# First norm of the later tiles on a transposed copy of x, with its statistics sent through DRAM

**Profiler page.** How to read it: one execution, slowest core, us unless ns; L and a number is a source line. 1 busy time by engine, 2 the same in 40 slices (tenths; PEclk the granted TensorE clock), 3 DMA queues, 4 the chain that set the end, 5 groups by cost and what they waited for, 6 DMA issues and landing times.

```text
span 1686.5 us, 22398 instructions
## 1 busy us (share of the span) xinstructions
PE 1636.5 (97%) x9090; PEld 1324.1 (79%) x9090; DVE 818.4 (49%) x1449; ACT 742.9 (44%) x1136; POOL 119.1 (7%) x120
## 2 busy tenths in 40 slices
PE   4599999999999999999999999999999999999998
PEld 3478888787887878888787887878888787887887
DVE  6663634637255463634637255462644636345331
ACT  5453543535344353543535345353443535345342
POOL 1100101001010100101001010100101001010000
PEclk7699999999999999999999999999999999999999
DMA  7100000000000000000000000000000000000000
GB/s 300 42 1 13 16 12 16 0 16 12 12 16 0 21 7 12 16 9 19 0 16 12 12 16 0 16 12 12 16 1 27 0 16 12 12 17 1 1 13 13
DMA packets 21094, 32.60 MB, mean 19 GB/s; under 512 B 976, under 2 KB 19408, under 8 KB 19536
## 3 DMA queue, kind: packets, MB, share of 16 engines
q1 hardware_dynamic: 21072, 32.30, 5.6%
HBM read 23.91 MB, written 8.39 MB: 19 GB/s over the span
## 4 chain that ended last, share of the span: by engine, by line
PE 86%; DVE 8%; issue 3%; ACT 2%; DMA 0%; POOL 0%; DVEq 0%; SPq 0%; POOLq 0%; ACTq 0%
PE ffn_banks L309 68%; PE att_banks L445 4%; PE att_banks L462 3%; PE att_banks L417 3%; PE att_banks L454 2%; DVE a_lo L607 2%; DVE a_f L602 2%; PE att_banks L410 2%; DVE mx L641 2%; DVE probs L637 1%; PE att_banks L405 1%; PE att_banks L399 1%; PE att_banks L336 1%; DVE stage L595 1%; PE att_banks L434 1%
## 5 line engine op out<-in xcount | busy, mean ns | idle before, releaser
L309 PE MATMUL ffn_banks<-a_hi,h_sb 128*128 128x512 f32 x1024 | 408.6, 399 | 0.0
L309 PE MATMUL ffn_banks<-b_hi,h_sb 128*128 128x512 f32 x1024 | 401.3, 392 | 0.0
L309 PE MATMUL ffn_banks<-a_lo,h_sb 128*128 128x512 f32 x1024 | 400.2, 391 | 0.0
L309 PE MATMUL ffn_banks<-b_lo,h_sb 128*128 128x512 f32 x1024 | 398.6, 389 | 0.0
L506 ACT ACTIVATE a_f<-ffn_banks,vec 128x512 f32<-128x512 f32 x128 | 88.2, 689 | 354.2 <-PE ffn_banks L309 354.2
L613 DVE TENSOR_TENSOR a_lo<-a_f,a_hi 128x512 fp32r<-128x512 f32 x128 | 88.6, 692 | 317.8 <-ACT a_hi L507 317.8
L309 PEld LDWEIGHTS ffn_banks<-a_hi,h_sb 128*128 128x128 f32 x1024 | 192.3, 188 | 46.0 <-issue 6.2
L613 DVE TENSOR_TENSOR b_lo<-b_f,b_hi 128x512 fp32r<-128x512 f32 x128 | 85.8, 690 | 286.1 <-ACT b_hi L507 286.1
L309 PEld LDWEIGHTS ffn_banks<-b_hi,h_sb 128*128 128x128 f32 x1024 | 192.3, 188 | 39.8
L309 PEld LDWEIGHTS ffn_banks<-b_lo,h_sb 128*128 128x128 f32 x1024 | 192.3, 188 | 39.7
L309 PEld LDWEIGHTS ffn_banks<-a_lo,h_sb 128*128 128x128 f32 x1024 | 192.5, 188 | 38.4
(11 more groups left out here) (81 smaller groups left out, 1942.6 us busy)
## 6 DMA issues: line engine op xcount, KB each, us to landing
x_in<-in_x SPq DMA_DIRECT2D x16, 512.0 KB, 3.8
stage<-in_h SPq DMA_DIRECT2D x8, 1024.0 KB, 14.2
out<-out_sb SPq DMA_DIRECT2D x16, 512.0 KB, 2.9
stage<-in_w SPq DMA_DIRECT2D x3, 1024.0 KB, 9.2
ctx_sb<-in_ctx_t SPq DMA_DIRECT2D x16, 154.0 KB, 2.2
w_att_sb<-in_w_att SPq DMA_DIRECT2D x1, 1024.0 KB, 7.2
vec<-in_vectors SPq DMA_DIRECT2D x1, 402.0 KB, 4.5
```

Of the source, the lines that this page charges most:

```text
L309: mm = nc.tensor.matmul(psum, left, right, start=(k == 0 and part == 0), stop=(k == rows - 1 and part == 1))
```

**Old kernel.**

| | before |
|---|---|
| median of 3 runs | 1685.14 us (1684.5 to 1686.07) |
| profiled execution, own time | 1688.33 us |
| its span | 1686.5 us |
| mean granted TensorE clock | 0.986 |
| TensorE busy | 1636.5 us, 97% |
| VectorE busy | 818.4 us, 49% |
| ScalarE busy | 742.9 us, 44% |
| GpSimd busy | 119.1 us, 7% |
| chain that ended last | TensorE 86%, VectorE 8%, issue 3%, ScalarE 2% |

**Reference program.**

```python
def reference(x, ctx, ...):            # x (32, 256, 256), ctx (32, 77, 256), f32
    # cross-attention, 8 heads of 32
    q = heads(layernorm(x) @ Wq.T + bq)
    k, v = heads(ctx @ Wk.T + bk), heads(ctx @ Wv.T + bv)
    attn = softmax(q @ k.T / sqrt(32) + causal)         # mask: query row < key column
    x = x + (attn @ v) @ Wo.T + bo
    # feed-forward, hidden 1024, ternary weights with a scale per output
    n = layernorm(x)
    h = silu(n @ w1.T * s1) * (n @ w2.T * s2)
    h = gelu(h @ h1.T * h1s)
    h = gelu(h @ h2.T * h2s)
    return x + h @ w3.T * s3
```

**Change tried.** The host also gives x as [feature, token] (`x_t`). For every tile but the first, that copy is loaded straight into `ln1_t`, which gets a place of its own. The statistics (mean and reciprocal deviation, 4 tokens a partition) are written to a DRAM tensor of two rows of 512, and read back into all 128 partitions; two VectorE operations over 128x1024 elements subtract and multiply by them. The T1 transposes and ScalarE's copy of them stay in the prologue only. The tokens of a tile are now laid over partitions as `(t p j)` instead of `(t j p)`, so that the attention's output is permuted where ScalarE copies it to `heads_t`. GpSimd adds the bias to `x_in` right after the statistics.

```diff
@@ -49,7 +49,7 @@
 
 
 ORDER = [
-    ("L1", 0), ("T1", 0), ("L1", 1), ("KV", 0), ("L1", 2), ("Q", 0), ("L1", 3), ("S", 0),
+    ("L1", 0), ("L1", 1), ("KV", 0), ("L1", 2), ("Q", 0), ("L1", 3), ("S", 0),
     ("L1", 4), ("L1", 5), ("S", 1), ("L1", 6), ("S", 2), ("L1", 7), ("L1E", 0), ("S", 3),
     ("EXP", 0), ("EXP", 1), ("EXP", 2), ("EXP", 3),
     ("L2", 0), ("L2", 1), ("L2", 2), ("PT", 0), ("L2", 3), ("PT", 1), ("L2", 4), ("PV", 0),
@@ -79,9 +79,9 @@
 ]
 
 
-def build_kernel(nc, x, ctx_t, w_att, vectors, w1, w2, h1, h2, w3, out):
-    x_tiles = x.rearrange("(t j p) d -> t p j d", j=NQ, p=P)
-    out_tiles = out.rearrange("(t j p) d -> t p j d", j=NQ, p=P)
+def build_kernel(nc, x, x_t, ctx_t, w_att, vectors, w1, w2, h1, h2, w3, out):
+    x_tiles = x.rearrange("(t p j) d -> t p j d", j=NQ, p=P)
+    out_tiles = out.rearrange("(t p j) d -> t p j d", j=NQ, p=P)
     ctx_tiles = ctx_t.rearrange("t p k c -> t p (k c)")
 
     with ExitStack() as es:
@@ -120,7 +120,7 @@
         a_f32, _ = put("a_f32", [P, KH, TILE], at=a_lo_at)
         b_f32, _ = put("b_f32", [P, KH, TILE], at=b_lo_at)
 
-        ln1_t, _ = put("ln1_t", [P, KD, TILE], at=b_lo_at)
+        ln1_rows, _ = put("ln1_rows", [P, 2, TILE], at=b_lo_at)
         q_t, _ = put("q_t", [P, HG, TILE], at=b_lo_at + 4096)
         ctx_sb, _ = put("ctx_sb", [P, KD, NB * TK], at=b_lo_at + 8192)
 
@@ -134,6 +134,7 @@
         wq_sb, wk_sb, wv_sb, wo_sb = (w_att_sb[:, i] for i in range(4))
         x_in, _ = put("x_in", [P, NQ, D])
         xln, _ = put("xln", [P, NQ, D])
+        ln1_t, _ = put("ln1_t", [P, KD, TILE])
         x1_keep, keep_at = put("x1_keep", [P, NQ, D])
         out_sb, _ = put("out_sb", [P, NQ, D])
         stage.append(put("stage6", [P, CHUNK], at=keep_at)[0])
@@ -159,7 +160,8 @@
         st = [put(f"st{i}", [P, NQ, 6])[0] for i in range(2)]
         mv = [put(f"mv{i}", [P, NQ, 2])[0] for i in range(2)]
         veps = [put(f"veps{i}", [P, NQ])[0] for i in range(2)]
-        rstd = [put(f"rstd{i}", [P, NQ])[0] for i in range(2)]
+        rstd2 = put("rstd2", [P, NQ])[0][:]
+        ln1_stat, _ = put("ln1_stat", [P, 2, NQ])
         spare, _ = put("spare", [P, 1])
         warm, _ = put("warm", [P, 1])
         eps, _ = put("eps", [P, NQ])
@@ -169,6 +171,8 @@
         ones, _ = put("ones", [P, 1])
         flag, _ = put("flag", [1, 1], I32)
 
+        rows_dram = nc.dram_tensor("ln1_rows_dram", (2, TILE), F32, kind="Internal").ap()
+
         fb = es.enter_context(nc.psum_tensor("ffn_banks", [P, 4, 512], F32))
         ab = es.enter_context(nc.psum_tensor("att_banks", [P, 4, 512], F32))
 
@@ -191,6 +195,8 @@
         ln_rstd = [sem("ln1_rstd"), sem("ln2_rstd")]
         ln_ready = [sem("ln1_ready"), sem("ln2_ready")]
 
+        xt_loaded, rows_written, rows_loaded = sem("xt_loaded"), sem("rows_written"), sem("rows_loaded")
+        centered = sem("centered")
         t1_ready, ln1t_done, k_ready, v_ready = sem("t1_ready"), sem("ln1t_done"), sem("k_ready"), sem("v_ready")
         k_done, v_done, q_ready, q_done = sem("k_done"), sem("v_done"), sem("q_ready"), sem("q_done")
         masked, s_ready, max_done, shifted, exp_done = sem("masked"), sem("s_ready"), sem("max_done"), sem("shifted"), sem("exp_done")
@@ -249,6 +255,20 @@
             def load_x(t):
                 src = x_tiles[t] if isinstance(t, int) else x_tiles[bass.ds(t, 1)].rearrange("a p j d -> (a p) j d")
                 sp.dma_start(x_in[:], src).then_inc(x_loaded, 16)
+
+            def load_xt(t):
+                src = x_t[t] if isinstance(t, int) else x_t[bass.ds(t, 1)].rearrange("a p k q -> (a p) k q")
+                sp.dma_start(ln1_t[:], src).then_inc(xt_loaded, 16)
+
+            def write_rows(t):
+
+                sp.wait_ge(ln_rstd[0], 2 * t + 2)
+                sp.dma_start(rows_dram.rearrange("s (p j) -> p s j", p=P), ln1_stat[:]).then_inc(rows_written, 16)
+
+            def load_rows(t):
+                sp.wait_ge(rows_written, 16 * (t + 1))
+                src = rows_dram.rearrange("s q -> (s q)").unsqueeze(0).broadcast_to([P, 2 * TILE])
+                sp.dma_start(ln1_rows[:].rearrange("p s q -> p (s q)"), src).then_inc(rows_loaded, 16)
 
             def load_ctx(t):
                 src = ctx_tiles[t] if isinstance(t, int) else ctx_tiles[bass.ds(t, 1)].rearrange("a p c -> (a p) c")
@@ -271,11 +291,15 @@
                     if step == "O" and nxt:
                         sp.wait_ge(x1_done, a + 1)
                         load_x(a + 1)
+                        load_xt(a + 1)
+                    if step == "LN1S" and nxt:
+                        write_rows(a + 1)
                     if step == "CTX":
                         if f is None:
                             sp.wait_ge(v_ready, a + 1)
                         else:
                             sp.wait_ge(l3_ready, KH * f + KH)
+                        load_rows(a + 1)
                         load_ctx(a + 1)
                     if step == "L4" and n == 1:
                         sp.wait_ge(out_ready, 2 * f + 4)
@@ -507,7 +531,8 @@
                         nc.scalar.activation(hi[:, n, :], fb[:, n % 4, :], ACT.Gelu, scale=scale[:, n:n + 1]).then_inc(done, 1)
                     if step == "T1":
                         act.wait_ge(t1_ready, a + 1)
-                        nc.scalar.copy(ln1_t[:], ab[:, 0:2, :]).then_inc(ln1t_done, 1)
+                        nc.scalar.copy(ln1_t[:].rearrange("p k (q j) -> p k j q", j=NQ),
+                                       ab[:, 0:2, :].rearrange("p k (j q) -> p k j q", j=NQ)).then_inc(ln1t_done, 1)
                     if step == "KV":
                         act.wait_ge(k_ready, a + 1)
                         for g in range(HG):
@@ -539,8 +564,8 @@
                                            ab[0:TK, pair + 1, :].rearrange("p (h q) -> p h q", h=4)).then_inc(pt_dve_done, 1)
                     if step == "PV":
                         act.wait_ge(pv_ready, NB * a + n + 1)
-                        nc.scalar.copy(heads_t[:, :, n * TQ:(n + 1) * TQ],
-                                       ab[:, (2, 0)[n], :].rearrange("p (g q) -> p g q", g=HG)).then_inc(heads_done, 1)
+                        nc.scalar.copy(heads_t[:].rearrange("p g (j b q) -> p b g j q", j=NQ, b=NB)[:, n],
+                                       ab[:, (2, 0)[n], :].rearrange("p (g q j) -> p g j q", g=HG, j=NQ)).then_inc(heads_done, 1)
                     if step == "T2":
                         act.wait_ge(t2_ready, a + 1)
                         nc.scalar.copy(ln2_hi[:], ab[:, 0:2, :]).then_inc(ln2hi_done, 1)
@@ -565,11 +590,23 @@
                 op.then_inc(ln_mv[i], 1)
 
             def ln_apply(src, i, a):
-                dve.wait_ge(ln_rstd[i], a + 1)
+                dve.wait_ge(ln_rstd[i], 2 if i == 0 else a + 1)
+                scale = ln1_stat[:, 1, :] if i == 0 else rstd2
                 for j in range(NQ):
-                    op = nc.vector.tensor_scalar(xln[:, j, :], src[:, j, :], mv[i][:, j, 0:1], rstd[i][:, j:j + 1],
+                    op = nc.vector.tensor_scalar(xln[:, j, :], src[:, j, :], mv[i][:, j, 0:1], scale[:, j:j + 1],
                                                  ALU.subtract, ALU.mult)
                 op.then_inc(ln_ready[i], 1)
+
+            def ln1_apply_transposed(a):
+
+                def row(i):
+                    return ln1_rows[:, i:i + 1, :].broadcast_to([P, KD, TILE])
+
+                dve.wait_ge(xt_loaded, 16 * (a + 1))
+                dve.wait_ge(rows_loaded, 16 * (a + 1))
+                nc.vector.tensor_tensor(ln1_t[:], ln1_t[:], row(0), ALU.subtract).then_inc(centered, 1)
+                dve.wait_ge(centered, a)
+                nc.vector.tensor_tensor(ln1_t[:], ln1_t[:], row(1), ALU.mult).then_inc(ln1t_done, 1)
 
             def soften(n, a):
 
@@ -669,13 +706,15 @@
                         dve.wait_ge(x_loaded, 16 * (a + 2))
                         ln_stats_of(x_in, 0, a + 1)
                     if step == "LN1A":
-                        ln_apply(x_in, 0, a + 1)
+                        ln1_apply_transposed(a + 1)
 
 
             nc.vector.memset(ones[:], 1.0).then_inc(out_scaled, 2)
-            nc.vector.memset(eps[:], EPS)
+            nc.vector.memset(eps[:], EPS).then_inc(rows_written, 16)
             nc.vector.memset(minus_half[:], -0.5).then_inc(dve_consts, 1)
             nc.vector.memset(flag[:], 0).then_inc(ring_used, 2)
+            nc.vector.memset(spare[:], 0.0).then_inc(xt_loaded, 16)
+            nc.vector.memset(inexact[:], 0.0).then_inc(rows_loaded, 16)
             nc.vector.memset(inexact_row[:], 0.0).then_inc(stored, 16)
             dve.wait_ge(x_loaded, 16)
             ln_stats_of(x_in, 0, 0)
@@ -690,22 +729,25 @@
             def rstd_of(i, a):
                 pool.wait_ge(ln_mv[i], a + 1)
                 nc.gpsimd.tensor_tensor(veps[i][:], mv[i][:, :, 1], eps[:], ALU.add).then_inc(ln_veps[i], 1)
+                if i == 0:
```

(11 more changed lines are left out.)

**Effect.** The edit hardly moved the run time (-0.4%).

| | before | changed |
|---|---|---|
| median | 1685.89 us (1684.5 to 1688.72, 10 runs) | 1679.55 us (1677.86 to 1683.32, 10 runs) |
| ratio, 95% interval | | 0.996 (0.9951 to 0.9968) |
| profiled execution, own time | 1688.33 us | 1678.55 us |
| its span | 1686.5 us | 1676.8 us |
| TensorE busy | 1636.5 us | 1623.1 us |

The changed kernel is faster by 6.3 us, where 11.5 were forecast, and 1679.55 lies above the range. The two profiles lie 9.7 us apart, more than the medians: over all its measurements, executions of the kernel before gather in two groups, 1684.3 to 1686.6 and 1688.2 to 1688.9 us, and its first trace is one of the upper group.

The account below looks back on a forecast made before the run. The prediction took TensorE, busy 97% of the span, to bound the kernel. From 1685.1 us it took 12.3 for the steady tiles and added 0.8 for the first pass, giving 1673.6 us, range 1670 to 1679.

Parts of the forecast that it names:

- The steady tiles: Fourteen tiles after the first pass: removing the first-norm transposes saves 0.88 us each, 12.3 us, with no new wait.
- the strongest way to be slower: In each tile, the 128-times-read row lands 9 us after issue: 2 us wait, about 1703 us; slower had chance 0.08.
- VectorE's two passes: In a steady tile, two passes over 1024 elements per partition: at most 2.8 us together instead of 2.35.
- The first pass: At the lower clock: waiting for the statistics' write and load eats the 1.97 us saved and perhaps 1 us more.
- the rows' round trip: In the first pass, statistics' write and load before VectorE's next work: about 6 us, with TensorE's other work some 7 us.
- The prologue: Ahead of the first pass: no term in the sum; TensorE's waits, a few microseconds, were placed nearly all in the start.
- The sum: Whole kernel: 1685.1 - 12.3 + 0.8 = 1673.6 us; chance of faster 0.89, same 0.03, slower 0.08.
- ScalarE's copies: In the tiles that lose the first-norm transposes: ScalarE loses a copy of 1 us per tile.

**Why the prediction had the steady tiles right and the time wrong.**

**The steady tiles: right.** The first-norm transposes of fourteen tiles were to bring 0.88 us each, 12.3 us, with no new wait. From the first pass's query product to the end the kernel before takes 1598.9 to 1599.0 us in three traces, the changed one 1586.5 in two: 12.4 us. The kernel before with nothing but these transposes and their copy left out of the later tiles (their queries then come from tile zero's x) ends this part in 1586.5 as well, so the additions cost the steady tiles nothing. The rows land in 3.9 us, for 3.8 forecast and 7 allowed, and the strongest way to be slower, a row read 128 times landing late, did not come. VectorE's two passes take 1.2 and 2.2 us, 3.4 together and more than the 2.8 that were called their most, but the slack held them.

**The first pass: the right wait, a term mis-sized.** The first pass is the feed-forward of tile zero with the attention of tile one. The forecast was a net loss of 0.8 us in it, where the rows' round trip stands between the statistics and VectorE's next work. By its own terms (a round trip of 6 us and passes of 2.8, less 7 us of other work) TensorE's wait was 1.8 us, less than the 1.97 us saved, and the loss was added to that without a working. The round trip itself took what was forecast, 1.6 us for the write and 4.5 for the load. Against the two lower traces of before the changed kernel loses 2.1 us from tile zero's second-norm transposes to tile one's query product (18.5 for 16.4). Two things were off. The 1.97 us of the first-norm transposes to be set against it came from a trace in which the clock rose late; in the other two traces they take 1.10 us. And the forecast missed that the context load is queued behind the rows: TensorE stood 3.6 us at the key product waiting for it. With the statistics of tile one taken before the second norm is applied in the prologue, so that write and load start about 7 us earlier, this stretch fell from 18.7 to 15.1 us and the time to 1673.7 us. With the context load alone put early it fell by 1 us, because VectorE, 7.3 us idle for the rows, then held the third group of the first layer: the rows were the longer part.

**The prologue: the step that failed.** The sum took 1685.1 and let nothing move ahead of the first pass. The prediction read TensorE's waits as a few microseconds and TensorE as the bound. In the trace of before these waits sum to 43.2 us, all but 0.4 of them in the first 100 us: there VectorE, ScalarE and DMA set the pace. Two of them:

```profile
PE ffn_banks L473 <- DVE inexact_row L589: 8.2, 1, 8.2
PE att_banks L417 <- ACT ln_t L510: 1.1, 1, 1.1
```

The second, for the copy of tile zero's transposes, is 2.0 us in the changed kernel. The new layout of the tokens makes ScalarE's copy of tile zero's transposes strided, and it takes 1.95 us for 1.01, on the path. The prediction counted ScalarE's copies as a saving and did not price the one that stays. After it TensorE also runs slower in the attention of tile zero: the granted clock between 40 and 50 us was 0.50 and 0.53 in the two traces of the changed kernel, 0.67 to 0.77 in the three of before. Together the second-norm transposes of tile zero start at 71.0 us, for 67.2 and 67.5 in the lower traces of before. The layout put alone into the kernel before made it slower, 1688.1 for 1686.0 us (by 0.8 to 4.2), and the copy made contiguous in the changed kernel took it to 1674.8 us.

**The sum, from the lower traces of both kernels.** Changed at 1677.8 us against before at 1684.4 and 1684.7: prologue +3.6, first pass +2.1, the rest -12.4, together -6.7 us; with the changed kernel's other trace, of 1678.6 us, +4.2, +2.3 and -12.4, together -5.9. The medians differ by 6.3. Of the 6 us between the forecast of 1673.6 and the 1679.6 measured, the prologue is then some 4 us and the first pass about 1.4; the median of before, 0.8 us above the 1685.1 that the sum began with, is the rest. So the main cause of the measured gain is the 0.89 us per tile that TensorE no longer spends on transposes, and the main cause of its being half of what could be had is the start: 12.9 us came with the transposes left out alone (though its prologue, 69.7 us in the trace, was 2.3 us longer than in the lower traces of before), 6.3 with the change, and both repairs of the start (statistics early, copy contiguous) brought the changed kernel to 1672.8 us.

**What stays open.** The copy explains 0.95 us of the prologue's 3.6. The rest goes with the clock, and the slow course of the clock does not need the new layout. From the end of that copy to the second-norm transposes it took 50.4 us in the two lower traces of before and 50.6 with the copy contiguous, 53.4 and 53.0 in the two traces of the changed kernel, but also 53.0 in the first trace of before and 53.1 with the transposes of later tiles left out, both with the old layout. The experiments don't settle why the changed kernel drew the slow course both times: the kernel with the early statistics has the same prologue instructions and the same strided copy, and had 0.84 between 40 and 50 us and the transposes at 69.5 us, with four of six executions within 1.4 us of its best and two 5 us above. By the Trainium skill, "TensorE: Matmul & The Clock Gate", section "What's actually happening", the default state of the array is throttled and activity releases it, and one kernel's number of slow matmuls differs from run to run. The three traces of the kernel before agree with the second point: 1.10, 1.10 and 1.97 us for the same eight transposes.

**What to carry to other kernels.**

Work taken out of the bottleneck engine's queue in a steady loop comes off to the tenth of a microsecond if the slack of what replaces it is counted from the trace; do the same count for the first pass, where a round trip through DRAM has nothing to hide behind and loads queued behind it come late too. Price every side effect of a change of layout where it is not hidden, the prologue above all, and read from the waits of each stage which engine bounds it: TensorE was busy 97% of this span and still waited 43 us in its first 100. And before adding differences to a median, see whether the traced execution is near the median: here the trace was 2.4 us off, over a third of the gain.

**What the hardware showed that was not expected.**

- VectorE's multiplication over 128x1024 f32, with two operands in SBUF, took 1.22 us in the first pass, with GpSimd done, and 2.20 in a steady tile, where GpSimd's addition to `out_sb` of 128x512 took 2.13 us instead of 1.29. In the steady tile, VectorE's subtraction ran from 883.43 to 884.64 us and its multiplication from 884.68 to 886.88; GpSimd's timeline beside them:

```profile
883.67 2.13 POOL L756 TENSOR_TENSOR out_sb<-out_sb,x_keep 128x512 f32<-128x512 f32 x1 [5.05 <-DVE out_sb L655]
887.56 1.29 POOL L756 TENSOR_TENSOR out_sb<-out_sb,x_keep 128x512 f32<-128x512 f32 x1 [1.76 <-DVE out_sb L655]
```

  GpSimd started 0.24 us after the subtraction and ran 0.84 us longer than alone; the multiplication started while GpSimd was at work and ended 1.08 us after it (886.88 and 885.80). Each seems to wait for the other to finish. The Trainium skill, "SBUF — State Buffer", section "Who interferes with whom", has it so: a VectorE instruction with two SBUF inputs and a GpSimd instruction that reads SBUF exclude each other, and the one that started first goes on. The trace agrees.
- A load of one 4 KB row in DRAM into all 128 partitions (512 KB) landed in 3.9 us, like a plain load of 512 KB (3.6 to 4.4 us); the write of 4 KB in pieces of 16 bytes landed in 1.6 us.
- ScalarE's copy of 1024 f32 per partition from PSUM took 1.95 us with a strided write to SBUF and 1.01 without; the permuted copy of 512 per partition to `heads_t`, strided on its reads, took 0.59 us as before, and TensorE's transposes wrote PSUM with a stride in the same 0.89 us.
